# Gated cross-attention with a routed expert stage: the expert stage turned, its weights brought by DMA into a ring of eight

## The chip, the cores and the metric

The kernel runs on one core of a Trainium2 chip. The metric is the device time in microseconds of one execution, lower being better. Three runs of the kernel before stand at 712.4 us median (711.5 to 713.7). The profiled execution is one more run of the same program.

## The reference, cut to what matters

Input x is 128 sequences of 64 tokens of 128 values (8192 tokens). First a gated cross-attention with 16 heads of 8 values and rotary turning, with a layer norm ahead; its result is added to x. Then a second layer norm and a mixture of 8 experts of which each token takes its best two:

```
logits = xn @ gate_w.T + gate_b;  top_v, top_i = top_k(logits, 2)
h0 = xn @ w0[e].T + b0[e]          # 128 -> 256
h1 = xn @ w1[e].T + b1[e]          # 128 -> 256
out_e = (h0 * silu(h1)) @ w2[e].T + b2[e]   # 256 -> 128
x = x + tanh(g_ffn) * sum over the two experts of softmax(top_v) * out_e
```

All of it is float32.

## The kernel before, in words

The program has a section for each engine (SP for direct DMAs, PE, ACT, POOL, DVE), written out by hand in program order; engines meet at counted semaphores only. Three stages follow each other.

The **attention and routing stage** (`steps`) takes 64 tiles of 128 tokens in a software pipeline of laps of 8 steps. At its end POOL scatters each token's normalized row, twice, into `rows_dram`, a region per expert, by indirect DMA (L821). In this stage SP also loads the experts' weights: `load_expert` issues four DMAs per expert (`w01` 256 KB, `w2` 128 KB, `b01` 256 KB and `b2` 64 KB spread over all partitions). When routing ends, DVE works out the list of blocks: 136 blocks of 128 rows, each of one expert, sorted by expert. `blk_row_i` holds each block's row in DRAM, and `lap_experts_i` one word per lap of eight blocks with the eight expert numbers as base-8 digits.

The **expert stage** (`block_steps`) takes the 136 blocks, one entering per step. The lags say how many steps later a part runs: ROWS_T 0, META and HIDDEN 1, GLU 2, ACT_T 3, RESULT 4. For a block, in the order of its data: SP loads its rows (L464, ring of 8); PE transposes them (L648); ACT copies them to `rows_t` (L758); PE multiplies, rows stationary and the expert's `w01` moving with 512 columns, so that tokens lie on partitions (L665, two passes); DVE adds the bias `b01`, 512 wide (L1161, `hid`); ACT applies silu to 256 columns (L771); DVE multiplies the two halves (L1156, `act_sb`); PE transposes the product in two halves (L656); ACT copies it to `act_t` (L763); PE multiplies with `w2` (L681, four passes); DVE adds `b2` (L1175, `y`); ACT scales by the token's weight (L775, `yw`); POOL scatters the result by indirect DMA (L896). DVE also copies two columns of each block aside (L1148, L1149, META).

Within one step the engines do their parts for different blocks in a written order. PE: ROWS_T, ACT_T, HIDDEN, RESULT. ACT: ROWS_T, ACT_T, silu, yw. DVE: META, GLU, bias of HIDDEN, bias of RESULT. PE and DVE address the weights and biases by registers: they load a lap's word (`lap_word`, `last_and_this_lap`, L373) and divide its digits out (`experts_near`). The loop body holds a pair of laps, so a loop turn comes each 16 blocks. SP loads rows four list entries at a time, each entry checked against its bounds.

The **last stage** reads each token's two results (16 DMAs of 512 KB), adds them (DVE, POOL) and stores x.

Of the kernel before, what the change touches and what calls it, by code (L numbers as in the profile page):

```python
# [16 lines left out]
F32 = mybir.dt.float32  # L17
# [33 lines left out]
ROWS_T, META, HIDDEN, GLU, ACT_T, RESULT = 0, 1, 1, 2, 3, 4  # L51
BLOCK_DRAIN = 4
# [33 lines left out]
def block_steps(engine, lap):  # L86


    def pair(ii, count):
        words = lap(ii, 8, ahead=True)  # L90
        lap(ii + 1, count, words)

    pair(0, 8)
    with engine.Fori(1, BLOCKS // 16) as jj:
        pair(2 * jj, 8)
    pair(BLOCKS // 8 - 1, BLOCK_DRAIN)

# [9 lines left out]

assert BLOCKS // 8 % 2 == 1


def flamingo_block(nc, a, out):
    with ExitStack() as ctx:
# [7 lines left out]
        rows_dram = nc.dram_tensor("rows_by_expert", [E * REGION + P, ROW], F32, kind="Internal").ap()  # L120
        result_dram = nc.dram_tensor("results_by_slot", [2 * TOKENS, D], F32, kind="Internal").ap()
# [33 lines left out]
        w01 = sb("w01", [P, E * 2 * H])  # L155
        b01 = sb("b01", [P, E * 2 * H])
        w2 = sb("w2_sb", [P, E * 2 * D])
        b2 = sb("b2_sb", [P, E * D])
# [62 lines left out]
        place_value = sb("place_value", [P, 8])  # L221
        digits = sb("digits", [P, BLOCKS])
        lap_experts = sb("lap_experts", [P, BLOCKS // 8])
        lap_experts_i = sb("lap_experts_i", [P, BLOCKS // 8 + 1], I32)
        blk_row_i = sb("blk_row_i", [P, BLOCKS], I32)

# [3 lines left out]
        hid = sb("hid", [P, 2, 2 * H])  # L230
        silu = sb("silu", [P, 2, H])
        act_sb = sb("act_sb", [P, 2, H])
# [97 lines left out]
        h_done = sem("hidden_done")  # L330
        hb_done = sem("hidden_biased")
        silu_done = sem("silu_done")
        act_done = sem("act_done")
        at_done = sem("act_turned")
        at_ready = sem("act_t_ready")
# [11 lines left out]
        W_LOADS = 2  # L347
# [23 lines left out]
        def listed(engine, table, first, count, most):  # L371

            return list(nc.values_load_multi_w_load_instructions(  # L373
                table[0:1, bass.ds(first, count)], engines=(engine,), min_val=0, max_val=most)[1])

        def lap_word(engine, ii):

            return listed(engine, lap_experts_i, ii + 1, 1, E ** 8 - 1)[0]

        def last_and_this_lap(engine, ii):  # L380
            if isinstance(ii, int) and ii == 0:
                return None, lap_word(engine, ii)
            return listed(engine, lap_experts_i, ii, 2, E ** 8 - 1)

        def experts_near(words):

            before_lap, now = words

            def expert(i):
                word = now if i >= 0 else before_lap  # L390
                return word // E ** (i % 8) % E
            return expert


        @program.sync
        def _(sp):
# [3 lines left out]
            def load_expert(e, part):  # L400

                if part == 0:
                    sp.dma_start(w01[:, bass.ts(e, 2 * H)], a["w01"][:, bass.ts(e, 2 * H)]).then_inc(w_in2, 16)
                elif part == 1:
                    sp.dma_start(w2[:, bass.ts(e, 2 * D)], a["w2"][:, bass.ts(e, 2 * D)]).then_inc(w_in2, 16)
                elif part == 2:
                    sp.dma_start(b01[:, bass.ts(e, 2 * H)], wide(a["b01"][bass.ts(e, 2 * H)], P)).then_inc(w_in2, 16)
                elif part == 3:
                    sp.dma_start(b2[:, bass.ts(e, D)], wide(a["b2"][bass.ts(e, D)], P)).then_inc(w_in2, 16)
# [24 lines left out]
            for part in range(4):  # L434
                load_expert(0, part)
# [10 lines left out]
            sp.dma_start(rows_dram[E * REGION:E * REGION + P, :], pad_rows[:]).then_inc(pads, 16)  # L446
            sp.wait_ge(pad_ready, 1)
# [5 lines left out]
            sp.wait_ge(list_ready, 2)  # L453
# [4 lines left out]
            def load_blocks(lap, again):  # L458
                for quad in (0, 4):
                    at = listed(mybir.EngineType.SP, blk_row_i, 8 * lap + quad, 4, E * REGION)  # L460
                    for k in range(quad, quad + 4):
                        if again:
                            sp.wait_ge(weight_done, 8 * lap + k - 7)
                        sp.dma_start(rows[:, k, :], rows_dram[bass.ds(at[k - quad], P), :]).then_inc(r_in[k], 16)  # L464
# [34 lines left out]
        def _(pe):  # L499
# [4 lines left out]
            pe.wait_ge(setup_done, 1)  # L504

# [132 lines left out]

            pe.wait_ge(w_in2, 64 * E)
            pe.wait_ge(list_ready, 2)  # L640

            def block_step(ii, k, expert, hidden_at):
                if block_runs(ii, k, ROWS_T):
                    j = block(ii, k, ROWS_T)
                    pe.wait_ge(r_in[k], 16 * ii + 16)
                    if block_runs(ii, k, ROWS_T + 2):
                        pe.wait_ge(rt_ready, j - 1)
                    nc.tensor.transpose(ps[:, 2 + k % 2, 0:P], rows[:, k, 0:D], ident[:]).then_inc(rt_done, 1)  # L648
                if block_runs(ii, k, ACT_T):
                    j = block(ii, k, ACT_T)  # L650
                    r = (k - ACT_T) % 2
                    pe.wait_ge(act_done, j + 1)
                    if block_runs(ii, k, ACT_T + 2):
                        pe.wait_ge(at_ready, j - 1)
                    for c in range(2):
                        last = nc.tensor.transpose(ps[:, 4 + r, c * P:(c + 1) * P],  # L656
                                                   act_sb[:, r, c * P:(c + 1) * P], ident[:])
                    last.then_inc(at_done, 1)
                if block_runs(ii, k, HIDDEN):
                    j = block(ii, k, HIDDEN)  # L660
                    r = (k - HIDDEN) % 2
                    pe.wait_ge(rt_ready, j + 1)
                    if block_runs(ii, k, HIDDEN + 2):
                        pe.wait_ge(hb_done, j - 1)
                    nc.tensor.matmul(ps[:, r, :], rows_t[:, r, :], w01[:, bass.ds(hidden_at, 2 * H)],  # L665
                                     start=True, stop=True).then_inc(h_done, 1)


                result_at = next_at = None
                if block_runs(ii, k, RESULT):  # L670
                    result_at = nc.snap(expert(k - RESULT) * (2 * D), engines=[mybir.EngineType.PE])
                if k < 7 and block_runs(ii, k + 1, HIDDEN):
                    next_at = nc.snap(expert(k + 1 - HIDDEN) * (2 * H), engines=[mybir.EngineType.PE])
                if block_runs(ii, k, RESULT):
                    j = block(ii, k, RESULT)
                    r = (k - RESULT) % 2
                    pe.wait_ge(at_ready, j + 1)
                    if block_runs(ii, k, RESULT + 2):
                        pe.wait_ge(yb_done, j - 1)
                    for c in range(2):  # L680
                        last = nc.tensor.matmul(ps[:, 6 + r, 0:D], act_t[:, r, c, :],  # L681
                                                w2[:, bass.ds(result_at + c * D, D)], start=(c == 0), stop=(c == 1))
                    last.then_inc(y_done, 1)

                return next_at

            def lap(ii, count, words=None, ahead=False):
                words = words or last_and_this_lap(mybir.EngineType.PE, ii)
                expert, next_words = experts_near(words), (words[1], None)
                hidden_at = expert(-HIDDEN) * (2 * H) if block_runs(ii, 0, HIDDEN) else None  # L690
                for k in range(count):
                    hidden_at = block_step(ii, k, expert, hidden_at)
                    if ahead and k == 4 and block_runs(ii, 8, ROWS_T):
                        next_words = (words[1], lap_word(mybir.EngineType.PE, ii + 1))
                return next_words
# [5 lines left out]
        def _(act):  # L701
# [7 lines left out]
            act.wait_ge(setup_done, 1)  # L709

# [43 lines left out]
            def block_step(ii, k):  # L754
                if block_runs(ii, k, ROWS_T):
                    j = block(ii, k, ROWS_T)
                    act.wait_ge(rt_done, j + 1)
                    nc.scalar.copy(rows_t[:, k % 2, :], ps[:, 2 + k % 2, 0:P]).then_inc(rt_ready, 1)  # L758
                if block_runs(ii, k, ACT_T):
                    j = block(ii, k, ACT_T)  # L760
                    r = (k - ACT_T) % 2
                    act.wait_ge(at_done, j + 1)
                    nc.scalar.copy(act_t[:, r].rearrange("p c t -> p (c t)"),  # L763
                                   ps[:, 4 + r, 0:2 * P]).then_inc(at_ready, 1)
                if block_runs(ii, k, HIDDEN):
                    j = block(ii, k, HIDDEN)
                    r = (k - HIDDEN) % 2
                    act.wait_ge(hb_done, j + 1)
                    if block_runs(ii, k, HIDDEN + 2):
                        act.wait_ge(act_done, j - 1)  # L770
# [476 lines left out]
```

## Time and profile before

| | |
|---|---|
| median of three runs | 712.4 us (711.5 to 713.7) |
| profiled execution, its own time | 713.78 us |
| its span in the profile | 712.0 us |
| mean granted TensorE clock | 0.936 of full |
| busy in the span: PE, DVE, POOL, ACT | 579.2, 581.7, 479.8, 424.9 us |
| chain that ended last, by engine | PE 36%, POOL 22%, issue 19%, DVE 11%, DMA 6% |

A busy time is the time in which an engine ran at least one instruction; "issue" is time in which the engine waited for nothing that the profile shows, which is time of its instruction stream. Instructions of one engine overlap at their edges, so the start of the next can lie before the end of the one ahead: the step from start to start is what an instruction costs in a row of its like, and its whole duration is what a waiting engine sees.

### The profile page before, as it was taken

How to read it: one execution, taken by the hardware profiler on the slowest of the kernel's cores; microseconds unless marked ns; L12 is line 12 of the kernel's file. 1: busy time of each engine (PE TensorE's matmuls, PEld its weight loads, DVE VectorE, ACT ScalarE, POOL GpSimd, SP SyncE). 2: the span in 40 equal slices, each digit the busy share in tenths (PEclk: the TensorE clock that was granted, in tenths of full speed). 3: DMA queues.
4: the chain of work that ended last, by engine and by line, in shares of the span. 5: the costliest groups of instructions: out<-in, count | busy, mean ns of one | idle time of the engine just before them, and what ended most of it. 6: DMA issues, size and time to landing. Idle time of an engine off the chain costs nothing.

```text
span 712.0 us, 22960 instructions
## 1 busy us (share of the span) xinstructions
PE 579.2 (81%) x5834; PEld 409.6 (58%) x5835; DVE 581.7 (82%) x1936; ACT 424.9 (60%) x1149; POOL 479.8 (67%) x767
## 2 busy tenths in 40 slices
PE   1889999989899898999986109999999999999400
PEld 0557776667666676666654005666666666676300
DVE  6569999999999999999996707887888887888442
ACT  1567777767677677777764006666666666666300
POOL 5644588888888888888888743555555555546465
PEclk9999999999999999999998559999999999999755
DMA  2221223223222232231110212222222222222299
GB/s 70 84 85 46 76 64 84 73 59 102 61 78 76 61 91 67 70 87 57 42 41 31 68 45 72 76 79 71 74 77 70 75 78 73 78 67 68 70 336 316
DMA packets 71905, 58.75 MB, mean 83 GB/s; under 512 B 13980, under 2 KB 63519, under 8 KB 71856
## 3 DMA queue, kind: packets, MB, share of 16 engines
q1 hardware_dynamic: 63152, 41.16, 20.9%
q0 software_dynamic: 8448, 16.93, 6.9%
q8 instruction: 23, 0.38, 0.2%
q14 instruction: 26, 0.21, 0.1%
q10 hardware_dynamic: 256, 0.07, 0.1%
HBM read 32.21 MB, written 22.23 MB: 76 GB/s over the span
## 4 chain that ended last, share of the span: by engine, by line
PE 36%; POOL 22%; issue 19%; DVE 11%; DMA 6%; SPq 2%; ACT 1%; POOLq 1%; ACTq 1%; DVEq 1%
PE ps L665 16%; POOL rows_by_expert L821 9%; PE ps L681 8%; POOL rstd L841 4%; PE ps L656 4%; DMA k_bd<-results_by_slot 3%; POOL x_sb L882 2%; PE ps L648 2%; DVE peak L995 2%; DMA rows_by_expert<-routed,place_i 2%; POOL share L872 1%; SPq L428 1%; DVE routed L1021 1%; DVE hid L1161 1%; PE ps L596 1%
## 5 line engine op out<-in xcount | busy, mean ns | idle before, releaser
L896 POOL DMA_INDIRECT results_by_slot<-yw,home_i x136 | 133.2, 980 | 117.0 <-issue 67.8
L821 POOL DMA_INDIRECT rows_by_expert<-routed,place_i x128 | 130.1, 1017 | 33.6 <-issue 31.2
L665 PE MATMUL ps<-w,rows_t 128*128 x272 | 144.8, 614 | 0.0
L681 PEld LDWEIGHTS ps<-w_sb,act_t 128*128 128x128 f32 x544 | 81.8, 191 | 64.1 <-issue 61.5
L771 ACT ACTIVATE silu<-hid 128x256 f32<-128x256 f32 x136 | 56.7, 417 | 82.2 <-DVE hid L1161 77.9
L1161 DVE TENSOR_TENSOR hid<-ps,b 128x512 f32<-128x512 f32 x136 | 93.9, 690 | 7.3 <-PE ps L665 2.4
L717 ACT COPY probs_t<-ps 128x512 f32<-128x512 f32 x128 | 68.9, 589 | 38.1 <-PE ps L536 31.3
L522 PE MATMUL ps<-k_bd,q_rot 64*64 64x512 f32 x512 | 69.7, 612 | 24.3 <-DVE probs L1002 20.2
L536 PEld LDWEIGHTS ps<-ident,probs 128*128 128x128 f32 x512 | 54.9, 141 | 53.0 <-issue 33.7
L681 PE MATMUL ps<-w_sb,act_t 128*128 x544 | 82.9, 275 | 0.0
L746 ACT ACTIVATE probs<-probs 128x512 f32<-128x512 f32 x128 | 73.2, 619 | 12.0 <-DVE probs L1002 9.8
L1002 DVE TENSOR_TENSOR probs<-ps,peak 128x1024 f32<-128x1024 f32 x64 | 78.4, 1224 | 0.2
L995 DVE TENSOR_REDUCE peak<-ps 128x16 f32<-128x1024 f32 x64 | 77.4, 1210 | 0.0
L596 PE MATMUL ps<-turned,kq_by_dim 128*128 128x256 f32 x256 | 74.2, 413 | 2.2 <-ACT turned L721 1.8
L1156 DVE TENSOR_TENSOR act_sb<-hid,silu 128x256 f32<-128x256 f32 x136 | 57.9, 426 | 20.3 <-ACT silu L771 16.3
L536 PE MATMUL ps<-ident,probs 128*128 128x128 f32 x512 | 70.6, 281 | 1.0 <-ACT probs L746 0.9
L648 PE MATMUL ps<-ident,rows 128*128 128x128 f32 x136 | 38.2, 281 | 31.7 <-DMA rows<-rows_by_expert 26.1
L841 POOL TENSOR_TENSOR rstd<-var_eps,minus_half 128x2 f32<-128x2 f32 x74 | 53.1, 718 | 5.8
L721 ACT COPY turned<-ps 128x512 f32<-128x512 f32 x74 | 44.5, 601 | 19.4 <-PE ps L556 10.9
L656 PE MATMUL ps<-ident,act_sb 128*128 128x128 f32 x272 | 52.9, 276 | 0.8 <-DVE act_sb L1156 0.8
L775 ACT ACTIVATE yw<-y_sb,weight 128x128 f32<-128x128 f32 x136 | 52.6, 387 | 1.1 <-DVE y_sb L1175 0.9
L974 DVE TENSOR_TENSOR rope_mul<-ps,by_dim 128x512 f32<-128x512 f32 x64 | 44.1, 689 | 11.0 <-PE ps L596 8.9
(139 smaller groups left out, 1229.3 us busy)
## 6 DMA issues: line engine op xcount, KB each, us to landing
rows<-rows_by_expert SPq DMA_DIRECT2D x136, 65.0 KB, 1.8
k_bd<-results_by_slot SPq DMA_DIRECT2D x16, 512.0 KB, 5.0
x_sb<-in_x SPq DMA_DIRECT2D x64, 64.0 KB, 2.4
ctx_in<-in_ctx SPq DMA_DIRECT2D x64, 64.0 KB, 2.3
k_bd<-k_rot SPq DMA_DIRECT2D x256, 16.0 KB
out<-x_sb SPq DMA_DIRECT2D x16, 256.0 KB, 4.4
results_by_slot<-yw,home_i POOLq DMA_INDIRECT x136
w<-in_w SPq DMA_DIRECT2D x8, 256.0 KB
```

Of the source, the lines that this page charges most:

```text
L536: last = nc.tensor.transpose(pt_ps[:, u, j * P:(j + 1) * P], probs[:, r, u, 2 * j:2 * j + 2, :].rearrange("p h k -> p (h k)"), ident[:])
L596: last = nc.tensor.matmul(proj_ps[:, 256 * turn:256 * turn + 256], w[:, turn, :], turned[:, r:r + 2, src, :], start=True, stop=True)
L656: last = nc.tensor.transpose(ps[:, 4 + r, c * P:(c + 1) * P], act_sb[:, r, c * P:(c + 1) * P], ident[:])
L665: nc.tensor.matmul(ps[:, r, :], rows_t[:, r, :], w01[:, bass.ds(hidden_at, 2 * H)], start=True, stop=True).then_inc(h_done, 1)
L681: last = nc.tensor.matmul(ps[:, 6 + r, 0:D], act_t[:, r, c, :], w2[:, bass.ds(result_at + c * D, D)], start=(c == 0), stop=(c == 1))
L746: nc.scalar.activation(v, v, ACT.Exp, scale=SCALE).then_inc(exp_done, 1)
L821: nc.gpsimd.indirect_dma_start(out=rows_dram, out_offset=bass.IndirectOffsetOnAxis(ap=place_i[:, r, slot:slot + 1], axis=0), in_=routed[:, ...
L841: nc.gpsimd.tensor_tensor(rstd[:, r, :], var_eps[:, r, :], minus_half[:], ALU.pow).then_inc(rstd_done, 1)
L896: nc.gpsimd.indirect_dma_start(out=result_dram, out_offset=bass.IndirectOffsetOnAxis(ap=home_i[:, r, :], axis=0), in_=yw[:, r, :], in_offs ...
L995: nc.vector.tensor_reduce(peak[:, r], v, AX.X, ALU.max).then_inc(peak_done, 1)
L1002: nc.vector.tensor_tensor(probs[:, r], v, peak[:, r].unsqueeze(3).to_broadcast([P, 2, 8, S]), ALU.subtract).then_inc(shifted, 1)
L1161: nc.vector.tensor_tensor(hid[:, r, :], ps[:, r, :], b01[:, bass.ds(hidden_at, 2 * H)], ALU.add).then_inc(hb_done, 1)
```

## The change

The expert stage is turned: the hidden products are made with the expert's weights stationary and the rows moving, so that the hidden units lie on partitions. Then the product of the halves is already in the form that the second multiplication needs, and ACT_T (two transposes, one copy, one step of the pipeline) is gone. The biases become one value per partition: silu takes b1 as its bias operand, and DVE adds b0 and multiplies in one instruction (`scalar_tensor_tensor`). Both are done in two halves of 128 columns and read PSUM. ACT's order in a step becomes ROWS_T, RESULT, HIDDEN; DVE's META, GLU, RESULT; PE's ROWS_T, RESULT, HIDDEN (eight passes of 128 columns, each with a weight load).

The weights and biases of all experts are first gathered in `wall_dram`, 900 values a row and 128 rows an expert (460.8 KB), by DRAM to DRAM copies in the attention stage (three an expert); the columns of b0 and b1 come by one transpose and one copy in the setup and one DMA before the expert stage. In the expert stage SP loads `wall[:, k]`, the k-th of eight entries, for a block if its expert differs from that of the block eight before (always for the first eight), by a DMA with a condition. `blk_row_i` now holds, in one word per block, the row, the expert and the condition; SP reads eight at a time without bounds checks. The lap words, and all register addresses on PE and DVE, are gone, and the loop body holds one lap, so a loop turn comes each 8 blocks.

```diff
-ROWS_T, META, HIDDEN, GLU, ACT_T, RESULT = 0, 1, 1, 2, 3, 4
-BLOCK_DRAIN = 4
+ROWS_T, META, HIDDEN, GLU, RESULT = 0, 1, 1, 2, 3
+BLOCK_DRAIN = 3
+WALL = 2 * H + 2 * D + D + 4
...
+    lap(0, 8)
+    with engine.Fori(1, BLOCKS // 8) as ii:
+        lap(ii, 8)
+    lap(BLOCKS // 8, BLOCK_DRAIN)
...
 # SP
+            sp.dma_start(b01_rows[:], a["b01"].rearrange("(r p) -> r p", p=P)).then_inc(w_in, 16)
...
+            sp.wait_ge(w_in2, 48 * E + 16)
...
             def load_blocks(lap, again):
+                code = listed(mybir.EngineType.SP, blk_row_i, 8 * lap, 8, 16 * E * REGION + 15, ...)
+                for k in range(8):
+                    if again:
+                        sp.wait_ge(weight_done, 8 * lap + k - 7)
+                    sp.dma_start(rows[:, k, :], rows_dram[bass.ds(code[k] // 16, P), :]).then_inc(r_in[k], 16)
+                    if again:
+                        sp.wait_ge(yb_done, 8 * lap + k - 7)
+                    sp.dma_start(wall[:, k, :], wall_dram[bass.ds(code[k] // 2 % 8 * P, P), :],
+                                 cond=code[k] % 2).then_inc(wall_in[k], 16)
...
 # PE, after ROWS_T and RESULT
+                    pe.wait_ge(rt_ready, j + 1)
+                    pe.wait_ge(wall_in[q], 16 * (ii + (k - HIDDEN) // 8) + 16)
+                    if block_runs(ii, k, HIDDEN + 2):
+                        pe.wait_ge(act_done, j - 1)
+                    for w, done in ((1, h1_done), (0, h0_done)):
+                        for c in range(2):
+                            last = nc.tensor.matmul(ps[:, 2 * r + w, c * P:(c + 1) * P],
+                                                    wall[:, q, w * H + c * P:w * H + (c + 1) * P],
+                                                    rows_t[:, r, :], start=True, stop=True)
+                        last.then_inc(done, 1)
...
 # ACT, after ROWS_T and yw
+                    act.wait_ge(h1_done, j + 1)
+                    if block_runs(ii, k, HIDDEN + 2):
+                        act.wait_ge(act_done, j - 1)
+                    for c in range(2):
+                        nc.scalar.activation(silu[:, r, c, :], ps[:, 2 * r + 1, c * P:(c + 1) * P], ACT.Silu,
+                                             bias=wall[...]).then_inc(silu_done, 1)
...
 # DVE, GLU, then the bias of RESULT
+                    dve.wait_ge(h0_done, j + 1)
+                    dve.wait_ge(silu_done, 2 * j + 2)
                     if block_runs(ii, k, GLU + 2):
+                        dve.wait_ge(y_done, j - 1)
+                    for c in range(2):
+                        last = nc.vector.scalar_tensor_tensor(
+                            act_t[:, r, c, :], ps[:, 2 * r, c * P:(c + 1) * P], wall[..., WALL - 4 + c:WALL - 3 + c],
+                            silu[:, r, c, :], ALU.add, ALU.mult)
+                    last.then_inc(act_done, 1)
```

## Rows read from the trace of the kernel before

**Rows 1.** Busy time of each engine by stage, clock granted to PE, DMA share.

```profile
core 0: us, PE busy (x) PEld busy (x) DVE busy (x) ACT busy (x) POOL busy (x), PEclk, DMA share, GB/s
0.00:416.00 416.00, 344.32 (x4610) 249.75 (x4611) 372.69 (x1240) 267.42 (x604) 321.90 (x611) 0.96 0.24 68
...
426.00:661.00 235.00, 229.06 (x1192) 155.71 (x1193) 191.55 (x665) 152.98 (x531) 126.37 (x129) 0.99 0.27 73
661.00:671.50 10.50, 5.80 (x34) 4.05 (x32) 4.72 (x16) 4.53 (x14) 6.85 (x7) 0.89 0.06 17
671.50:712.00 40.50, 0.00 (x0) 0.00 (x0) 12.71 (x16) 0.00 (x0) 20.81 (x16) 0.50 0.90 311
```

**Rows 2.** Chain of waits: one steady block, and two loop turns.

```profile
504.64 0.45 PE ps L681 x4
505.08 0.11 PE ps L648
505.19 0.22 PE ps L656 x2
505.41 0.86 PE ps L665 x2
506.27 0.44 PE ps L681 x4
...
592.63 0.78 issue
...
620.73 0.78 issue
```

**Rows 3.** Instructions of the first transpose: duration in ns, first and last start.

```profile
L648 PE MATMUL ps<-ident,rows x136: 272/273/477, 425.9 to 660.9; 128*128 128x128 f32 x136
```

**Rows 4.** Timeline of one steady step on ACT and DVE: start, duration.

```profile
504.19 0.38 ACT L775 ACTIVATE yw<-y_sb,weight 128x128 f32<-128x128 f32 x1
504.31 0.42 DVE L1156 TENSOR_TENSOR act_sb<-hid,silu 128x256 f32<-128x256 f32 x1 [0.16 <-ACT silu L771]
504.48 0.24 ACT L758 COPY rows_t<-ps 128x128 f32<-128x128 f32 x1
504.63 0.37 ACT L763 COPY act_t<-ps 128x256 f32<-128x256 f32 x1
504.77 0.69 DVE L1161 TENSOR_TENSOR hid<-ps,b 128x512 f32<-128x512 f32 x1
505.38 0.28 DVE L1175 TENSOR_TENSOR y_sb<-ps,b_sb 128x128 f32<-128x128 f32 x1
505.50 0.42 ACT L771 ACTIVATE silu<-hid 128x256 f32<-128x256 f32 x1 [0.50 <-DVE hid L1161]
505.58 0.14 DVE L1148 CAST home_i<-rows 128x1 int32<-128x1 f32 x1
505.82 0.39 ACT L775 ACTIVATE yw<-y_sb,weight 128x128 f32<-128x128 f32 x1
```

**Rows 5.** Groups: activations with a bias and a scale operand, and with a scale.

```profile
L739 ACT ACTIVATE xn<-x_sb,shift,rstd 128x128 f32<-128x128 f32 x24 | 11.9, 494 | 8.6 <-POOL shift L845 8.4
...
L775 ACT ACTIVATE yw<-y_sb,weight 128x128 f32<-128x128 f32 x136 | 52.6, 387 | 1.1 <-DVE y_sb L1175 0.9
```

**Rows 6.** Loads of the lap words by PE's queue.

```profile
L373 PEldq TENSOR_LOAD <-lap_experts_i x17: 307/491/556, 410.6 to 648.0; - x17
```

**Rows 7.** Timeline of POOL: a scatter while it catches up, and the last one.

```profile
639.48 0.98 POOL L896 DMA_INDIRECT results_by_slot<-yw,home_i  x1 [0.30 <-issue]
...
670.12 0.98 POOL L896 DMA_INDIRECT results_by_slot<-yw,home_i  x1 [0.30 <-issue]
```

**Rows 8.** SP's queue: the first four row loads, and its register work per list entry.

```profile
423.86 1.93 SPq L464 DMA_DIRECT2D rows<-rows_by_expert  x4
...
L373 SPq FUSED_REGOPS  x160: 51/147/173, 401.6 to 644.7; - x160
```

**Rows 9.** A large load (KB, us to landing), and a stretch of large transfers.

```profile
by_row<-in_by_row SPq DMA_DIRECT2D x1, 456.5 KB, 3.2
...
675.00:678.00 3.00, 0.00 (x0) 0.00 (x0) 1.43 (x2) 0.00 (x0) 1.08 (x1) 0.50 1.02 418
```

More of the change, by code:

```diff
@@ L220, in flamingo_block @@
         blk_em = sb("blk_em", [P, BLOCKS])
[L221 to L224, printed above, removed]
         blk_row_i = sb("blk_row_i", [P, BLOCKS], I32)
+        blk_new = sb("blk_new", [P, BLOCKS])
+        blk_code = sb("blk_code", [P, BLOCKS])
         rows = sb("rows", [P, 8, ROW])
         rows_t = sb("rows_t", [P, 2, P])
-        hid = sb("hid", [P, 2, 2 * H])
-        silu = sb("silu", [P, 2, H])
-        act_sb = sb("act_sb", [P, 2, H])
+        silu = sb("silu", [P, 2, 2, P])
         act_t = sb("act_t", [P, 2, 2, P])
@@ L369, in all_counted, with listed @@
             return values
-        def listed(engine, table, first, count, most):
+        def listed(engine, table, first, count, most, safe=None):
             return list(nc.values_load_multi_w_load_instructions(
[L374 to L392, printed above, removed]
+                table[0:1, bass.ds(first, count)], engines=(engine,), min_val=0, max_val=most,
+                skip_runtime_bounds_check_because=safe)[1])
         @program.sync
@@ L433, in _ @@
                 place_keys(0, k)
-            for part in range(4):
+            for part in range(3):
                 load_expert(0, part)
@@ L458, in load_blocks @@
             def load_blocks(lap, again):
[L459 to L464, printed above, removed]
+                code = listed(mybir.EngineType.SP, blk_row_i, 8 * lap, 8, 16 * E * REGION + 15,
+                              "the list is made from counts of rows on the chip, 128 to a block, clamped to the last expert")
+                for k in range(8):
[6 more added lines that the diff above has]
+                                 cond=code[k] % 2).then_inc(wall_in[k], 16)
             load_blocks(0, False)
@@ L504, in _ @@
             pe.wait_ge(setup_done, 1)
+            nc.tensor.transpose(ps[:, 0, 0:4 * E], b01_rows[:], ident[0:4 * E, 0:4 * E]).then_inc(b_turned, 1)
+            pe.wait_ge(b_cols_done, 1)
             def step(ii, k):
@@ L647, in block_step @@
                         pe.wait_ge(rt_ready, j - 1)
[L648 to L673, printed above, removed]
+                    nc.tensor.transpose(ps[:, 4 + k % 2, 0:P], rows[:, k, 0:D], ident[:]).then_inc(rt_done, 1)
                 if block_runs(ii, k, RESULT):
@@ L681, in block_step, with lap @@
                         last = nc.tensor.matmul(ps[:, 6 + r, 0:D], act_t[:, r, c, :],
-                                                w2[:, bass.ds(result_at + c * D, D)], start=(c == 0), stop=(c == 1))
+                                                wall[:, q, 2 * H + c * D:2 * H + (c + 1) * D],
+                                                start=(c == 0), stop=(c == 1))
                     last.then_inc(y_done, 1)
[L685 to L690, printed above, removed]
+                if block_runs(ii, k, HIDDEN):
+                    j = block(ii, k, HIDDEN)
+                    r = (k - HIDDEN) % 2
+                    q = (k - HIDDEN) % 8
+                    pe.wait_ge(rt_ready, j + 1)
[8 more added lines that the diff above has]
+                        last.then_inc(done, 1)
+            def lap(ii, count):
                 for k in range(count):
[L692 to L695, printed above, removed]
+                    block_step(ii, k)
             block_steps(pe, lap)
@@ L709, in _ @@
             act.wait_ge(setup_done, 1)
+            act.wait_ge(b_turned, 1)
+            nc.scalar.copy(b01_cols[:], ps[:, 0, 0:4 * E]).then_inc(b_cols_done, 1)
             def step(ii, k):
@@ L757, in block_step @@
                     act.wait_ge(rt_done, j + 1)
[L758 to L770, printed above, removed]
-                    nc.scalar.activation(silu[:, r, :], hid[:, r, H:2 * H], ACT.Silu).then_inc(silu_done, 1)
+                    if block_runs(ii, k, ROWS_T + 2):
+                        act.wait_ge(h0_done, j - 1)
+                    nc.scalar.copy(rows_t[:, k % 2, :], ps[:, 4 + k % 2, 0:P]).then_inc(rt_ready, 1)
                 if block_runs(ii, k, RESULT):
@@ L899, in block_step, with lap @@
                         oob_is_err=False).then_inc(y_out[r], 16)
-            def lap(ii, count, words=None, ahead=False):
+            def lap(ii, count):
                 for k in range(count):
```

115 lines of the change are left out of this document (45 added, 70 removed).

## The prediction, made before the changed kernel was run

> **What bounds the kernel now.** I read the stages first. The expert stage begins when the last scatter of rows lands and SP's row loads start; its first transpose is at 425.9 and its last at 660.9 [rows 1, 3]. In these 235 us PE is busy for 229, DVE 192, ACT 153, POOL 126, and the DMA engines for 27% [rows 1]. The stages on both sides are not touched in what bounds them, so the forecast is that of this stage.
>
> The chain of waits runs through PE without a gap: 0.45 (L681), 0.11 (L648), 0.22 (L656), 0.86 (L665), and the next block 1.63 us after the one before [rows 2]. A pass of 128 columns with its own weight load costs 0.11 there, one of 512 columns 0.43. The steady pace is PE's own work. The stage is longer than its steady pace: 135 steps of 1.63 are 220 us, and the first transposes span 235.0 [rows 3]. The missing 15 us are in the loop: the same "issue" gap of 0.78 comes back after 28.10 us, 16 blocks, which at 1.63 would be 26.1 [rows 2]. These 2.0 us per pair of laps are word loads (0.5 each, [rows 6]), bounds checks and divisions on PE and DVE.
>
> The second bound is less plain and decides the forecast. ACT and DVE pass work to and fro, and within a step their order makes a loop: `hid` (0.69) releases silu (0.42), silu releases `act_sb`, which must be out of the way before the next `hid` [rows 4]. With hand-overs of 0.03 that is 0.69+0.03+0.42+0.03+0.34 = 1.51 us a step, just under PE's 1.63.
>
> **Part by part. PE.** Gone are the two transposes (0.22). The two passes of 512 columns (0.86) become eight of 128 with a load each, 8 x 0.11 = 0.88. The step is 0.11+0.44+0.88 = 1.43 to 1.44 us; register work goes. If PE stayed the bound, 0.19 a block would be saved.
>
> **ACT and DVE.** The new order has a loop of its own, one step long. Silu of a block (two halves) releases GLU (two halves); DVE's next instruction is the bias of RESULT for the block before; this releases `yw`; and only then does ACT, in its written order, start the next silu. Nothing in the loop waits for PE, since the product of two steps before is enough for PE to go on. Its terms:
> - first half of silu, start to start, then the second half in full. It reads PSUM and has one pointer operand. From below: the 128-column copy from PSUM takes 0.24 and the next starts 0.15 after it [rows 4]; a pointer operand costs the difference between `xn` with two (0.494) and `yw` with one (0.387), 0.11 [rows 5]. This gives 0.35, and 0.25 start to start. From above: `yw` itself, 0.39 and 0.29. I take the lower, because at 256 columns the rows show PSUM read faster too (0.37 against 0.42 for silu from SBUF, [rows 4]).
> - hand-over to GLU: 0.03 after `hid` or silu, but 0.13 from PE's product (ends 504.64) to `hid` (504.77) [rows 2, 4]. GLU has three waits in a row where each of those shown has one or two; I take the middle, 0.08.
> - two halves of GLU, start to start 0.20 each, as L1175 to L1148 for a 128-column read of PSUM; no row shows this instruction form. Its product of 128 columns can't be under 0.13 (the slope of L1161 against L1175, 0.41 for 384 columns) nor, with a pointer read like ACT's, over 0.31.
> - bias of RESULT in full 0.28, hand-over 0.03, `yw` start to start 0.29 [rows 4].
>
> Sum: 0.25+0.35+0.08+0.20+0.20+0.28+0.03+0.29 = **1.68 us a step**, above PE's 1.44 and slightly above today's 1.63. From below 1.61, with a hand-over of 0.03 and a little less on the halves; from above, with the upper silu and the late hand-over, 1.81.
>
> The Trainium skill (ScalarE: Activation LUTs, section "What ACT_TABLE_LOAD costs") gives 186 ns + 0.833 ns per element and 93 ns for each pointer operand, with no lower price for PSUM. By it a half of silu takes 386 ns, start to start 293, and an estimate of the loop made with it is 1.76 us a step. This rule speaks against the change; the row of `yw` (387 ns, [rows 5]) agrees with it for SBUF.
>
> **The loop and register work.** The 2.0 us per pair go from PE and DVE. What stays is a loop turn per lap, now 16. DVE and ACT can run it while they wait in the loop above (DVE has 1.0 of 1.68 free of GLU and the bias), so I put 0.05 each, 0.8 in all; if nothing covered them, each might cost a good part of the 0.78 gap, at most 12.
>
> **SP.** Per block a second DMA with a condition, and one more wait: a row load is now queued behind the wait for `yb_done` of eight blocks before, and behind the copy. Four row loads take 1.93 from the first start to the last end, 0.53 apart [rows 8]. Two are 1.06; the expert's address and the condition are one to three register instructions of 0.15 more; the word load is shared by eight. That is 1.25 to 1.6 us a block, under 1.68, so it is hidden by the loop above. The checks (0.15 an entry, [rows 8]) go.
>
> **Transfers.** A copy is 460.8 KB; at 418 GB/s [rows 9] 1.10 us. Rows and results use 27% of 1.74 us a block now, 0.47 [rows 1]. A block with a copy needs 1.57 us of the DMA engines, under 1.68. The copy is issued at about five steps before its block enters and used one step after, over 9 us; a load of 456.5 KB lands in 3.2 [rows 9]. Some 7 changes of expert bring 8 copies each, all hidden. In the first lap the product waits for a copy instead of rows (3.2 against some 2 us), but SP saves checks before its first DMA; PE is at half clock there and slow anyhow: +0.5, between -1 and +3.
>
> **Ends.** The last scatter starts 9.2 us after the last transpose today [rows 3, 7]. There is one step less, and POOL needs no more than 0.98+0.30 = 1.28 a scatter [rows 7]: about 1.7+3x1.28, with some slack 6.2 us. -3.0, between 0 and -4. The setup gets one load more ahead of DVE's start: +0.2, at most one DMA spacing, 0.53. The attention stage loses eight issues that nothing waits for: 0. Clock: PE will be busy 86% of a step; it was busy 83% of the first 416 us at a granted 0.96 [rows 1], so full clock stays.
>
> **Sum** against the profiled execution (713.8): 135 x 1.68 = 226.8 in place of 235.0, -8.2; ends -3.0; start, turns and setup +1.5; 704.1. The median of the runs is 1.4 lower than that execution: **703 us**. With 1.61 a step it is 693, with 1.81 720; no change would be 1.75.
>
> **Rivals.**
> - *PE is the bound* after all (the loop is looser than I read it): 1.44 a step, 194.4, so 670. For it: PE had no gap so far. Against it: the written orders leave no other path. 0.08.
> - *The silu halves cost as `yw` does*, with a late hand-over besides: the ACT and DVE loop at 1.76 to 1.81, 713.5 to 720, slower than before. It decides from 1.75 on. For it: silu gets the very operand that makes `yw` dear, and is split in two; against it: PSUM reads are cheaper in every row. The skill's rule above is this case without the late hand-over. 0.20.
> - *The fetch side*: SP's two issues, waits and arithmetic take over 1.68, or copies land late after a change of expert. At 1.85 a block 726. For it: 1.6 is near; against it: rows show 0.53 an issue. 0.12.
> - *The condition does not spare the copies*: 136 of them, 1.57 us of DMA a block, still under the loop; the same time, to be seen only in the bytes.
>
> The forecast with its own range 693 to 710 gets 0.60. The range 692 to 719 leaves out PE's pace and the fetch side. About 0.3% (2.1 us) is what a measurement can tell; "same" is 1.74 to 1.77 a step, 0.10. Faster takes the forecast, PE's pace and a bit of the rest: 0.69; slower 0.21.
>
> **What will show it.** First transposes 1.68 apart without gaps at laps; in the chain ACT and DVE in turn (silu, GLU, y, yw), and PE with idle time before RESULT; silu halves of 0.35 with 0.25 between starts; SP waiting for DVE; HBM reads some 29 MB of copies up. Wrong is the forecast if PE has no idle time, if the silu halves take 0.39, or if SP is never seen waiting.

## The result, and the profile after

The changed kernel takes **737.3 us** (median of four runs, 736.1 to 738.0), against 713.05 for the kernel before in the same comparison: a ratio of 1.034, 95% interval 1.032 to 1.036. The forecast was 703, with 692 to 719 as its range. Its profiled execution took 736.1 us, the span in it is 734.3, 22.3 longer than before.

The stages come first, by the same view as [rows 1], for the changed kernel: up to the expert stage, the expert stage, its drain, and the last stage.

```profile
core 0: us, PE busy (x) PEld busy (x) DVE busy (x) ACT busy (x) POOL busy (x), PEclk, DMA share, GB/s
0.00:430.00 430.00, 348.43 (x4611) 252.64 (x4611) 370.67 (x1231) 266.70 (x605) 322.77 (x610) 0.95 0.22 61
440.00:684.00 244.00, 230.48 (x1737) 199.07 (x1737) 123.53 (x667) 143.50 (x533) 127.51 (x131) 0.99 0.61 192
684.00:693.00 9.00, 4.55 (x32) 3.78 (x32) 3.01 (x15) 3.70 (x12) 5.34 (x6) 1.00 0.03 5
693.00:734.30 41.30, 0.00 (x0) 0.00 (x0) 12.84 (x16) 0.00 (x0) 20.84 (x17) 0.50 0.90 305
```

The row of the first transpose in the changed kernel, with first and last start, answers to [rows 3]:

```profile
L628 PE MATMUL ps<-ident,rows x136: 272/273/477, 440.3 to 683.6; 128*128 128x128 f32 x136
```

Read the two together. The first transpose has moved from 425.9 to 440.3: **14.4 us were lost before the changed stage began.** From first to last transpose it is 243.3 us in place of 235.0: **8.3 more in the stage.** From the last transpose to the end of the span it is 50.7 in place of 51.1. Two causes, then, and each is taken by itself.

**The attention stage.** The DVE waits between 40 and 424 us in the kernel before hold this line at the start of the loop's body, for waits that nothing in the profile explains (us in total, times, the longest):

```profile
DVE rope_mul L974 <- issue: 1.7, 4, 0.5
```

The same question to the changed kernel gives

```profile
DVE rope_mul L936 <- issue: 12.4, 4, 3.2
...
DVE peak L957 <- issue: 5.9, 4, 1.6
```

The 18.3 us against 1.7 are four events of some 4.6 us each. One of them on DVE's timeline:

```profile
137.36 0.18 DVE L1039 BATCH_NORM_AGGREGATE mv<-stats 128x2 f32<-128x6 f32 x1
140.77 0.69 DVE L936 TENSOR_TENSOR rope_mul<-ps,by_dim 128x512 f32<-128x512 f32 x1 [3.23 <-issue]
141.38 0.28 DVE L945 BATCH_NORM_STATS2 stats<-x_sb 128x6 f32 x1
143.20 1.22 DVE L957 TENSOR_REDUCE peak<-ps 128x16 f32<-128x1024 f32 x1 [1.54 <-issue]
```

L1039 is the end of one turn of the attention loop and L936 the beginning of the next; DVE stands still for 3.2 us at the turn and 1.5 more just behind it. No data are missing, only instructions. In the table of DMA queues one small line has changed, of before and then of after (packets, MB, share):

```profile
q14 instruction: 26, 0.21, 0.1%
```

```profile
q14 instruction: 42, 0.34, 0.2%
```

That is sixteen more packets of instructions, and the trace says when they came. Between 140 and 330 us, a stretch that lies inside the attention loop, the kernel before has no packet on this queue, and the changed kernel has

```profile
q14 instruction: 18, 0.15, 0.3%
```

They stand at the turns (three between 137 and 147 us) and none at all lies between 147 and 160, so the loop fetches instructions at its turns that the kernel before did not fetch there. The change did not touch the code of this loop. What it did touch is how many DVE instructions stand ahead of it: the eight memsets of `place_value` are gone.

**The expert stage.** One steady step of the changed kernel on ACT and DVE, the view of [rows 4]:

```profile
562.11 0.60 ACT L738 ACTIVATE silu<-ps,wall 128x128 f32<-128x128 f32 x2
562.27 0.33 SPq L445 DMA_DIRECT2D wall<-weights_by_expert  x1
562.61 0.26 ACT L725 COPY rows_t<-ps 128x128 f32<-128x128 f32 x1
562.75 0.61 DVE L1117 SCALAR_TENSOR_TENSOR act_t<-ps,wall,silu 128x128 f32<-128x128 f32 x2 [0.86 <-ACT silu L738]
...
563.27 0.28 DVE L1126 TENSOR_TENSOR y_sb<-ps,wall 128x128 f32<-128x128 f32 x1
...
563.59 0.40 ACT L729 ACTIVATE yw<-y_sb,weight 128x128 f32<-128x128 f32 x1 [0.72 <-DVE y_sb L1126]
...
563.89 0.61 ACT L738 ACTIVATE silu<-ps,wall 128x128 f32<-128x128 f32 x2
```

The bracket at the end of a row names what that instruction waited for. Silu releases GLU, GLU's engine then does the bias, the bias releases `yw`, and the next silu starts behind `yw` on ACT, 0.30 after its start: the loop of the forecast, closed at 1.78 us. The waits of the whole stage say the same, and that SP waits rather than being waited for (the last line is from the same view of SP's queue, which stands by itself):

```profile
DVE act_t L1117 <- ACT silu L738: 113.6, 129, 2.1
POOL results_by_slot L860 <- ACT yw L729: 101.4, 107, 13.4
ACT yw L729 <- DVE y_sb L1126: 67.3, 91, 0.9
```

```profile
SPq L445 <- DVE y_sb L1126: 24.4, 53, 0.7
```

### The profile page after: what moved, and what is told of

It is laid out like the page before. It is cut to its first block and busy times, and to the rows that moved or that the text cites. A ratio compares the mean times of both kernels' runs of the same rounds, so it can differ in the third digit from the quotient of the medians.

```text
span 734.3 us, 23380 instructions
## 1 busy us (share of the span) xinstructions
PE 583.5 (79%) x6379; PEld 455.5 (62%) x6379; DVE 510.0 (69%) x1927; ACT 413.9 (56%) x1150; POOL 481.2 (66%) x767
## 3 DMA queue, kind: packets, MB, share of 16 engines
q1 hardware_dynamic: 72304, 68.59, 31.6%
HBM read 92.80 MB, written 25.91 MB: 162 GB/s over the span
## 5 line engine op out<-in xcount | busy, mean ns | idle before, releaser
L1117 DVE SCALAR_TENSOR_TENSOR act_t<-ps,wall,silu 128x128 f32<-128x128 f32 x272 | 82.9, 346 | 120.0 <-ACT silu L738 113.6
L651 PE MATMUL ps<-rows_t,wall 128*128 128x128 f32 x1088 | 145.4, 277 | 0.0
L651 PEld LDWEIGHTS ps<-rows_t,wall 128*128 128x128 f32 x1088 | 134.1, 194 | 0.0
L729 ACT ACTIVATE yw<-y_sb,weight 128x128 f32<-128x128 f32 x136 | 54.6, 402 | 99.4 <-DVE y_sb L1126 67.8
L637 PE MATMUL ps<-wall,act_t 128*128 128x128 f32 x544 | 96.4, 300 | 12.7 <-DVE act_t L1117 4.7
L637 PEld LDWEIGHTS ps<-wall,act_t 128*128 128x128 f32 x544 | 71.0, 190 | 44.0 <-DVE act_t L1117 31.4
L520 PEld LDWEIGHTS ps<-ident,probs 128*128 128x128 f32 x512 | 57.6, 146 | 53.3 <-issue 34.4
L738 ACT ACTIVATE silu<-ps,wall 128x128 f32<-128x128 f32 x272 | 82.4, 353 | 0.5 <-PE ps L651 0.5
L520 PE MATMUL ps<-ident,probs 128*128 128x128 f32 x512 | 73.5, 289 | 0.9 <-ACT probs L711 0.9
L936 DVE TENSOR_TENSOR rope_mul<-ps,by_dim 128x512 f32<-128x512 f32 x64 | 44.2, 691 | 21.5 <-issue 12.4
L580 PEld LDWEIGHTS ps<-turned,kq_by_dim 128*128 128x128 f32 x256 | 44.4, 193 | 19.1 <-DVE rope_mul L936 8.2
```

Source lines behind the costliest of these rows:

```text
L520: last = nc.tensor.transpose(pt_ps[:, u, j * P:(j + 1) * P], probs[:, r, u, 2 * j:2 * j + 2, :].rearrange("p h k -> p (h k)"), ident[:])
L580: last = nc.tensor.matmul(proj_ps[:, 256 * turn:256 * turn + 256], w[:, turn, :], turned[:, r:r + 2, src, :], start=True, stop=True)
L651: last = nc.tensor.matmul(ps[:, 2 * r + w, c * P:(c + 1) * P], wall[:, q, w * H + c * P:w * H + (c + 1) * P], rows_t[:, r, :], start=True, ...
L738: nc.scalar.activation(silu[:, r, c, :], ps[:, 2 * r + 1, c * P:(c + 1) * P], ACT.Silu, bias=wall[:, (k - HIDDEN) % 8, WALL - 2 + c:WALL - ...
L1117: last = nc.vector.scalar_tensor_tensor(act_t[:, r, c, :], ps[:, 2 * r, c * P:(c + 1) * P], wall[:, (k - GLU) % 8, WALL - 4 + c:WALL - 3 + c],
```

## Experiments

### Where the attention stage lost its time

**Memsets back.** The changed kernel, with the removed instructions issued again on a tile that nothing reads:

```diff
             nc.vector.memset(blk_new[:, 0:8], 1.0).then_inc(d_set, 1)
+            for i in range(8):
+                nc.vector.memset(place_value[:, i:i + 1], float(E ** i)).then_inc(lst, 1)
```

(with the counts that wait for `lst` raised by eight).

> The changed kernel with the eight one-column memsets of VectorE's setup put back (on a tile that nothing reads), so that VectorE's program ahead of the attention loop is as long as before; nothing else differs. Theory A (the attention stage lost 14 us because VectorE's shorter setup moved its loop over a boundary of the blocks in which instructions are fetched, and each turn now waits for one more fetch): the first transpose of the expert stage comes back from 440 to 426 us, the 8192-byte packets of the instruction queue fall from 42 towards 26, and the time is 737 - 14 = 723 us. Rival B (the copies into DRAM, SyncE's order or the other engines' setup delay the attention stage): nothing moves, 737 us and 440 us. The expert stage keeps 1.79 us per block under both.

Measured: 721.1 us (720.4 to 721.8), 16.2 less than the changed kernel for eight instructions more, with 21 packets on the instruction queue and none of them between 140 and 330 us. The first transpose starts at 424.9, and the unexplained waits at the turns are short again:

```profile
DVE rope_mul L939 <- issue: 2.1, 5, 0.5
```

```profile
L629 PE MATMUL ps<-ident,rows x136: 272/273/477, 424.9 to 669.1; 128*128 128x128 f32 x136
```

```profile
q14 instruction: 21, 0.17, 0.1%
```

**Memsets late in the kernel before.** The other direction: the kernel before, with nothing of the change, its memsets issued behind the attention loop.

```diff
-            for i in range(8):
-                nc.vector.memset(place_value[:, i:i + 1], float(E ** i)).then_inc(lst, 1)
...
             steps(dve, step)
+            for i in range(8):
+                nc.vector.memset(place_value[:, i:i + 1], float(E ** i)).then_inc(lst, 1)
```

> The kernel before with its eight memsets of place_value issued behind the attention loop instead of ahead of it; the work is the same. Theory A: the attention loop of VectorE now lies where it lies in the changed kernel, within one instruction, so the stage loses the same 14 us: 713 + 14 = 727 us, the first transpose of the expert stage at about 440 us, and more packets on the instruction queue. Rival B: no change, 713 us.

Measured: 727.0 us against 712.8, ratio 1.021 (1.019 to 1.024). Its DVE waits show the pattern of the changed kernel, with 46 packets on the instruction queue:

```profile
DVE rope_mul L972 <- issue: 12.4, 4, 3.3
DVE stats L981 <- issue: 5.9, 4, 1.5
```

Its expert stage moved as a whole, by 10.9 us in the profiled execution (which is the shortest of the four), and kept its 234.9:

```profile
L648 PE MATMUL ps<-ident,rows x136: 272/273/478, 436.8 to 671.7; 128*128 128x128 f32 x136
```

So the 14 us have nothing to do with weights, copies or the expert stage. Rival B is out in both directions. What is left of the loss with the memsets back, 721.1 against 712.8, is the expert stage's.

**Sixty-four and 128 memsets.** The first kernel's edit with `range(64)` and `range(128)`, on a tile as wide.

> The changed kernel with 64 memsets of one column (on a tile that nothing reads) in VectorE's setup instead of none. Theory A, with the fetched block as its unit: what decides is where the loop begins within a block, so a shift by 64 gives the fast placement, as the shift by 8 did: 721 us plus at most 4 for the memsets. Rival K (each instruction ahead of the loop helps by its own delay, as a matter of timing): a time that differs from 721 by more than the memsets' own length.

> The same with 128 memsets. The packets of the instruction queue are 8192 bytes; if an instruction takes 64 bytes (a guess that this run tests), 128 of them are one whole block, and the loop begins at the same place within a block as with none: the slow attention stage is back, 737 us plus at most 8 for the memsets, with some 40 packets on the instruction queue. Rival K, or another size of an instruction: 721 to 729 us, about 21 packets.

Measured: 724.0 us with 64 (first transpose at 426.2, 21 packets), 737.3 with 128 (441.4, 43 packets). With 128 the waits are back as they were with none:

```profile
DVE rope_mul L939 <- issue: 12.2, 4, 3.2
DVE peak L960 <- issue: 6.1, 4, 1.7
```

0 and 128 are slow, 8 and 64 are fast. So it is not the number of instructions ahead of the loop that decides, and rival K (timing) is out. Four shifts fit a place within a unit of 128 instructions and rule out a unit of 64; they do not prove that every shift by 128 is neutral. 0.34 MB in 42 packets are 8.2 KB a packet, 64 bytes for each of 128 instructions. The Trainium skill states that width (Vector Engine (DVE) Microarchitecture Reference, section "Instruction fetch and dispatch (NX sequencer)"); the return of the slow stage at 128 agrees with it. That the loop fetches at its turns when it lies badly is shown by the times of the packets: 18 between 140 and 330 us with 0 memsets and with 128, 17 in the kernel before with its memsets late, none with 8 and with 64. That it then reaches into one block more than is kept ready is the reading that fits them; what is kept, and how much, no run here shows.

### What bounds the changed stage

**Silu first.** The changed kernel with ACT's two blocks of code in the other order: silu of block k-1, then `yw` of block k-3.

```diff
-                if block_runs(ii, k, RESULT):
-                    ... yw ...
                 if block_runs(ii, k, HIDDEN):
                     ... silu, two halves ...
+                if block_runs(ii, k, RESULT):
+                    ... yw ...
```

> The changed kernel with ScalarE's two steps of a block in the other order: silu of block k-1 ahead of yw of block k-3. Theory C (the expert stage is bound by the loop silu, GLU, matmuls of RESULT, bias, yw, next silu, at 1.79 us per block): the loop is open, and the next bound sets the period: SyncE at about 1.61 us with a copy, TensorE at 1.44. So 1.62 to 1.70 us per block, 12 to 23 us less in the stage, 714 to 725 us. Rival D (TensorE with the waits of its own steps, or contention with the 29 MB of copies, sets 1.79): under 3 us of gain, 734 to 737 us. The attention stage stays at 440 us under both, since no engine's program ahead of it changes length.

Measured: 698.2 us (697.8 to 699.2), 39.1 less than the changed kernel; the stage from first to last transpose goes from 243.3 to 207.8:

```profile
L628 PE MATMUL ps<-ident,rows x136: 272/273/477, 439.9 to 647.7; 128*128 128x128 f32 x136
```

The loop was the bound, as theory C has it, and rival D falls. The time is 16 us under C's range, because C put SyncE's 1.61 in every step: in the laps that copy nothing eight blocks take 11.6 us, 1.45 each, and only where copies run do they take longer, up to 13.8 behind the stage's start.

**Both.** The last edit and the memsets together.

> Both edits, the memsets back and silu ahead of yw. Theories A and C together: 714 to 725 less 14, 700 to 711 us, which is under the kernel before (713). A alone: 723. C alone: 714 to 725. Neither: 737.

Measured: **683.7 us** (682.7 to 684.7), ratio 0.960 to the kernel before (0.958 to 0.962). The two causes add up: 39.1 and 16.2 off 737.3 would be 682. Under the expected range for the same reason as above. Outside the laps that copy TensorE is now the bound. The first of these windows is the stage's start, the second has copies issued in its first 4 us only, the third has some in most of it:

```profile
425.00:445.00 20.00, 17.90 (x132) 17.08 (x133) 9.25 (x51) 12.06 (x41) 6.82 (x7) 0.80 0.86 279
...
465.00:505.00 40.00, 39.31 (x346) 38.50 (x345) 25.02 (x133) 28.47 (x106) 25.48 (x27) 1.00 0.48 148
505.00:545.00 40.00, 39.86 (x351) 39.19 (x350) 25.47 (x135) 28.70 (x108) 26.40 (x28) 1.00 0.82 270
```

and in the steady part the product follows every 1.45 us:

```profile
601.41 1.06 PE L652 MATMUL ps<-rows_t,wall 128*128 128x128 f32 x8
...
602.86 1.06 PE L652 MATMUL ps<-rows_t,wall 128*128 128x128 f32 x8
```

### Which terms of the loop were dear

The next four kernels start from the kernel with the memsets back (721.1 us), whose ACT and DVE loop is still closed.

**GLU without a pointer.**

```diff
-                        last = nc.vector.scalar_tensor_tensor(
-                            act_t[...], ps[...], wall[..., WALL - 4 + c:WALL - 3 + c], silu[...], ALU.add, ALU.mult)
+                        last = nc.vector.tensor_tensor(act_t[...], ps[...], silu[...], ALU.mult)
```

> The changed kernel with the eight memsets back, and each GLU half as a tensor_tensor product of PSUM and silu; the bias b0 is left out of the computation. The changed kernel's own SCALAR_TENSOR_TENSOR takes 346 ns with a start-to-start distance of 0.26 us, a TENSOR_TENSOR from PSUM of the same width 279 ns. Theory E (the pass's length is a term of the loop of 1.79 us): at 0.20 us from start to start each half gives back 0.06 to 0.07, the block 0.13, the stage of 135 steps 16 to 18 us: 721 less that, 703 to 705 us. Rival F (the loop is not closed by VectorE, the passes lie beside something else): under 3 us, 718 to 721.

**Silu without a bias:** the same for `bias=wall[...]` in ScalarE's two halves.

> The changed kernel with the eight memsets back, and silu without its bias operand; b1 is left out of the computation. Rule G (a column read as bias costs ScalarE a fixed time per pass): each half gets shorter by up to 0.09 us, the block by 0.18 and the stage by 25 us: 696 us. Theory H (ScalarE reads the column beside the pass, and the 353 ns are the PSUM pass itself): the halves keep 0.25 and 0.35 us, 720 to 722.

Measured: 706.9 us (14.2 less) and 698.5 us (22.5 less). GLU's group between 440 and 640 us, in the kernel with the memsets back and then without the pointer (us busy, mean ns of one):

```profile
L1120 DVE SCALAR_TENSOR_TENSOR act_t<-ps,wall,silu 128x128 f32<-128x128 f32 x223 | 68.0, 346 | 97.6 <-ACT silu L739 96.7 <-issue 0.9
```

```profile
L1120 DVE TENSOR_TENSOR act_t<-ps,silu 128x128 f32<-128x128 f32 x238 | 58.1, 286 | 102.2 <-ACT silu L739 102.2
```

and silu's without its bias, where it took 353 with it:

```profile
L739 ACT ACTIVATE silu<-ps 128x128 f32<-128x128 f32 x246 | 52.3, 263 | 0.0
```

Theory E holds, with the stage at 227.8 us in place of 244.2; from GLU's start to the start of the bias it is 0.40 us in place of 0.52. The median, 706.9, is 2 us above E's range and far below F's; the profiled run of this kernel, 704.2, is its shortest. This edit takes the column and the addition out together, so the 60 ns belong to the fused form as a whole, and what of them is the column's was not measured. Rule G holds and theory H falls: a bias column costs ScalarE 90 ns a pass, and the stage falls from 244.2 to 220.7, 1.5 less than the 25 that G named. The Trainium skill (ScalarE: Activation LUTs, "What ACT_TABLE_LOAD costs") has 93 ns for it, and the run agrees. By the rest of that rule, 186 ns + 0.833 per element, an estimate for 128 elements is 293 ns; the row from PSUM has 263, and the measurement decides.

### Whether the copies cost anything

**Copies in the first lap only:** the list's second operand of the comparison is the first.

> The changed kernel with the eight memsets back, and the list's condition 0 from the ninth block on: the weights of later experts are not fetched, so their blocks are computed with the first lap's weights. 8 copies in place of 64, 3.7 MB in place of 29.5. Theory I (the copies are hidden, only the loop of ScalarE and VectorE counts): 720 to 721 us, no change. Rival J (contention of the copies with rows and results makes the loop slow, or the laps at an expert's change wait for weights): 3 us or more off, and the spacing of blocks at the seven changes of expert falls.

```diff
-            ... (blk_new[:, 8:], blk_em[:, 8:], blk_em[:, 0:BLOCKS - 8], ALU.not_equal)
+            ... (blk_new[:, 8:], blk_em[:, 8:], blk_em[:, 8:], ALU.not_equal)
```

**Every block copied:** the condition is dropped.

> The changed kernel with the eight memsets back, and the copy without a condition: 136 copies of 450 KB, 62.7 MB. Theory I: a block with its copy takes the DMA engines 1.57 us (worked out in the prediction), under the 1.79 us of the loop, so the time stays at 721 us, or up to 5 us more where a copy runs late. Rival J: rows and results are delayed behind the copies, and each block gets longer by a tenth or more: 740 us or above.

```diff
-                                 cond=code[k] % 2).then_inc(wall_in[k], 16)
+                                 ).then_inc(wall_in[k], 16)
```

Measured: 722.3 and 721.8 us, 1.2 and 0.7 from 721.1, less than a measurement can tell, and the stage is 244.0 and 244.1 against 244.2. The queue of SP's transfers in the two pages, few copies and all:

```profile
q1 hardware_dynamic: 64240, 42.78, 20.8%
```

```profile
q1 hardware_dynamic: 82672, 101.77, 44.2%
```

59 MB between them, the DMA engines at 0.25 to 0.27 of their time in one and 0.96 to 0.98 in the other, and no time that shows. Theory I holds as long as a step is 1.8 us. So the same two edits were made on the kernel with both edits (683.7 us), where a step is 1.45.

> The kernel with both edits (memsets back, silu first; 683.7 us, 207.5 us from the first to the last transpose of the expert stage), and the list's condition 0 from the ninth block on, so that later experts' weights are not fetched and their blocks are computed with the first lap's. At 1.445 us per block TensorE alone would need 195 us for the stage. Theory L (with the loop open, rows wait behind the copies at the changes of expert): the stage falls by 4 to 9 us, 675 to 680 us. Rival M (the 12 us are the stage's start and the loop turns, where copies have no part after the first lap): 683 to 684 us.

> The kernel with both edits and the copy without a condition, 136 copies. A block with its copy takes the DMA engines 1.57 us, now over TensorE's 1.445, and SyncE about 1.61 with the laps' reads of the list. Theory N (the copies were free only because the loop was slower than they): the stage becomes bound by them, 135 steps of 1.57 to 1.65, 212 to 223 us, and the time 688 to 699 us. Rival O (they stay hidden): 683 to 685.

Measured: 675.4 us with eight copies, in L's range; the stage is 198.9 us. And **681.1 us** (680.2 to 681.3) with all 136, stage 204.4: against N, and a little under O's range. It is the fastest kernel here that computes the whole, ratio 0.955 (0.954 to 0.957) to the kernel before. Eight blocks take 11.9 us in its steady windows, 1.49 each where the kernel with eight copies has 1.45, at 399 GB/s and with the DMA engines busy all the time:

```profile
465.00:505.00 40.00, 40.00 (x353) 39.56 (x352) 25.48 (x135) 28.46 (x108) 25.99 (x28) 1.00 1.05 399
```

A block's copy, rows and results are 593 KB, and at 399 GB/s that is 1.49 us. So theory N has the right thing, the copies come to bind once the loop is open, and a price that is too high by 0.08. Copying everything is thus not slower than copying half (64 of 136), and by these two comparisons, each beside its own runs of the kernel before (712.8 and 712.9), 2.5 us faster. The likely reason is in SP's register work for one copy, with the condition in the kernel with both edits, then without it (min/median/max ns):

```profile
L446 SPq FUSED_REGOPS  x272: 37/164/293, 423.4 to 628.1; - x136
```

```profile
L446 SPq FUSED_REGOPS  x136: 129/136/151, 424.4 to 624.2; - x136
```

Two register instructions for each copy have become one. On SP's timeline a block with an executed copy takes 1.51 us with the condition and 1.25 without, from one row load to the next:

```profile
529.15 0.34 SPq L443 DMA_DIRECT2D rows<-rows_by_expert  x1
...
530.66 0.33 SPq L443 DMA_DIRECT2D rows<-rows_by_expert  x1
```

```profile
520.61 0.33 SPq L443 DMA_DIRECT2D rows<-rows_by_expert  x1
...
521.86 0.33 SPq L443 DMA_DIRECT2D rows<-rows_by_expert  x1
```

TensorE's pace is 1.45. With the turn of SP's own loop a lap of eight executed copies takes 13.19 us under the condition (row loads at 567.87 and 581.06), 1.65 a block. The condition puts SP over TensorE's pace just in the laps that copy. A block whose copy is skipped takes 1.25 too, so there the shorter issue pays for the condition. That this is the whole reason is argued, not shown: what of the eight microseconds between 675.4 and 683.7 is SP's and what the transfers', these runs do not divide further.

## Why the prediction was wrong, point by point

- **"The attention stage loses eight issues that nothing waits for: 0" failed**, and cost 14.4 of the 32 us between the forecast's sum (704.1) and the profiled execution (736.1). The eight issues are SP's loads, three an expert in place of four. VectorE's eight memsets, which went with the lap words, are in no term of the sum. As work they are nothing, but they decided where the loop behind them lies. The runs with 8, 64 and 128 memsets, and the kernel before with its own moved, settle it.
- **"Two halves of GLU, start to start 0.20 each" failed.** The other terms of the loop came within 0.04. In the changed kernel's timeline: silu's start to GLU's 0.64 (forecast 0.25+0.35+0.08 = 0.68), GLU's start to the bias's 0.52 (forecast 0.40), the bias to `yw` 0.32 (0.31), `yw` to silu 0.30 (0.29): 1.78 and not 1.68. The prediction had bounds of 0.13 and 0.31 a half for a form that no row showed, and took the value of the nearest simple form; for the form with the column it is 0.26. At 1.79 a step the 135 steps are 241.7 us and not 226.8, 14.9 more.
- **The mechanism inside the expert stage was right.** The loop of silu, GLU, bias and `yw`, TensorE idle ahead of RESULT, silu at 0.60 for the pair as 0.25+0.35, SP waiting for DVE and full clock (1.00 in the windows from 465 us on) all came. Putting silu first opens the loop and gives 39 us.
- **The rival with the dear silu** had 713.5 to 720, close to the 721.1 with the memsets back, but not for its reason: the halves of silu took the 0.25 and 0.35 of the forecast, and GLU passed the limit. That limit, 1.75 a step, was a little high: the run without the pointer has 1.67 between turns and 706.9 us beside 712.9, which by an estimate puts it at 1.67 + 6.0/135 = 1.71, as the drain gave back less than forecast.
- **The second loop of the kernel before**, read as 1.51, is not so loose. From 651 us on, the chain of waits runs through `hid`, silu and `act_sb`, and from one `hid` to the next it is 1.63, TensorE's own pace (655.86, 657.49 and 659.12): from `act_sb` to `hid` the rows have 0.46 (504.31 to 504.77, [rows 4]) and not 0.34. Before that the chain runs through PE, so the two were about level.
- **The drain, "-3.0", failed:** the last scatters of the changed kernel follow the loop's pace and only the last one POOL's own.

```profile
688.96 0.98 POOL L860 DMA_INDIRECT results_by_slot<-yw,home_i  x1 [0.87 <-ACT yw L729]
690.81 0.98 POOL L860 DMA_INDIRECT results_by_slot<-yw,home_i  x1 [0.87 <-ACT yw L729]
692.09 0.98 POOL L860 DMA_INDIRECT results_by_slot<-yw,home_i  x1 [0.30 <-issue]
```

  The last starts 8.5 us after the last transpose, 9.2 before: 2.3 us of the forecast's gain are missing. The sum took 1.28 between scatters while each still had to wait 1.8 for its `yw`.
- **Start and turns** were taken as +1.3 in the stage; the stage is 243.3 and its 135 steps of 1.79 are 241.7, so 1.6. Eight blocks take 14.4 us throughout, 1.80 each, of which a turn of the loop is 0.1.
- **SP's 1.25 to 1.6 a block** held within a lap: 1.25 with a skipped copy and 1.51 with one that is made; with the lap's turn the latter is 1.65, still under the loop. **The copies hidden** held at this pace, and their 1.57 us of the DMA engines was too high: with all 136 copied a step was 1.49.
- The sign that was named for them, 29 MB more of HBM reads, was the wrong row to read: the page gives 92.80 MB for 8, 64 and 136 executed copies alike. SP's queue counts what was moved: 42.78, 68.59 and 101.77 MB.

## What to carry to other kernels

An edit that adds or removes instructions ahead of a long loop can change that loop's time without touching it: when a stage that was not edited gets slower and an engine's waits are all "issue" at the turns, compare the packets on the instruction queue, and shift the loop by a few harmless instructions before looking for anything else. When two engines hand work to and fro, write down the order of each engine's instructions and look for the loop: here two blocks of ScalarE's code changed places, no instruction was saved, and 39 us were gained. An instruction that adds a bias column on its way is not free inside such a loop: 60 ns on VectorE, 90 on ScalarE, twice a block. And a forecast for a stage that the change leaves alone has to ask what stands ahead of it in each engine's program.

## What the runs showed of the hardware

- A loop of VectorE lost up to 3.2 + 1.5 us at each turn in one place and about 0.5 in another, with 18 and with no instruction packets between 140 and 330 us; the slow case was there with 0 and with 128 instructions put ahead, and not with 8 or 64.
- A pass of 128 columns from PSUM took 346 ns as a fused addition of a column and product and 286 as a plain product on VectorE, and 353 with and 263 without a bias column on ScalarE.
- 136 copies (62.7 MB) beside steps of 1.8 us cost nothing that shows, with the queues moving 327 to 331 GB/s in the stage's steady windows; with the loop open they moved 399 GB/s, and a step was 1.49 us in place of 1.45. A condition that spares a copy is not free: 1.51 in place of 1.25 us of SyncE's time for a block whose copy is made, and 1.25 for one whose copy is skipped.
